# A state-space and attention block on eight cores: the step sizes of the gates stage made twice in row groups, the second direction's convolutions on VectorE, weights loaded early, the sort head in parts

## The chip, the cores and the metric

One Trainium2 chip, eight cores. All cores run one program on their own share of the work and do not talk to each other: cores 0 to 3 compute the first image of the batch, cores 4 to 7 the second. The metric is the device time of the slowest core in microseconds (us), one launch. Engines are TensorE (PE, its weight loads PEld), VectorE (DVE), ScalarE (ACT), GpSimd (POOL) and SyncE (SP, which here issues every DMA).

## The reference

Two images of 256 channels by 2304 tokens go through a state-space layer, an attention layer and a mixture of eight experts. What matters here is the beginning of the first layer:

```
x_norm = layernorm(x_tok) * g + b
xp = silu(dwconv(in_proj(x_norm)))                    # 256 channels, 4 taps
scores = ((xp @ xproj[:16].T) @ dtproj.T + b) @ imp.T
rank_i = 0.5 + sum_j sigmoid(score_i - score_j)       # soft rank of each of 2304 tokens
x_sorted[floor(rank)] += x_norm * (1 - frac);  x_sorted[floor(rank)+1] += x_norm * frac
xz = m_in_proj(x_sorted)                              # 1024 rows: x part, z part
for direction in (forward, backward):                 # backward: tokens flipped
    u = silu(dwconv(x part, 4 taps) + conv_b)         # 512 channels
    xd = xproj @ u                                    # 16 ranks, 16 B rows, 16 C rows
    delta = softplus(dtproj @ xd[:16] + dt_b)         # the step sizes
    h = scan(exp(delta*A), delta*B*u);  y = h.C + D*u
```

After it come the scan itself, an output projection, causal attention with 128 heads of width 2, and the experts. Everything is float32 except the attention scores.

## The kernel before

Every core runs the same six stages one after the other, with a barrier of all engines between them: sort, gates, scan, projection, attention, experts. The orders are written out by hand: each engine has its own instruction list, and semaphores tie them. The change touches the first two stages only.

**Sort stage (`sort_stage`).** Its head turns x into tokens (PE transposes), stores them to `xtok`, takes means and variances on DVE, normalises (L444), turns the result back (L225, evacuated by DVE L449 and ACT L330 into `xnT`), multiplies with `w_in` (L245, ten column chunks, channel half by channel half), and copies the chunks into `padded` (ACT L343). The 4-tap convolution is one ACT pass (first tap, L345) and three DVE passes (L454) over each half's 2304 columns; `conv` lies over the memory of `tok`, so ACT waits for `xtok_out` first. Silu (L349) follows, then scores as a row (L259) and once more as columns (L264, 36 one-column matmuls). Meanwhile POOL applies gain and bias to `xn` (L420), and DVE splits weights and tokens into high and low parts (L461, L463). Then ACT runs 18 sigmoid passes that sum to ranks (L362), and PE sorts by matrix products (L277, L294).

**Gates stage (`gates_stage`).** First SP loads six small weight tensors and the engines wait for them. Tiles are numbered n = 0 to 7: direction d = n // 4, channel tile t = n % 4, each 128 channels by 2304 tokens. `ON_PE` names the (direction, tile) pairs whose convolution is done by PE with diagonal weight matrices (L712): (0,3), (1,2), (1,3). The others (`TAPPED`) take a first tap on ACT (L797) and three taps on DVE (L916). `xd` of direction 0 comes from L765, of direction 1 from `rows_chunk` (L719). `steps(n)` is the product with `w_dt` over 16 rows, 384 columns at a time into six banks (L752). ACT reads each half twice from those banks, as absolute value into `e` (L844) and as relu into `big` (L850), both with the bias column; then come exp (L853), square (L858) and log (L862). DVE makes a correction in four passes (L937 to L945), adds relu (L948) and multiplies by u (L951). PE turns the product (L738), ACT copies it (L833), and SP stores it. `sides(n)` and `turns(n - 1)` give the order of the extra work.

## Time and profile before

| | |
|---|---|
| median of 3 runs | 2383.85 us (2381.78 to 2391.23) |
| profiled execution | 2386.6 us |
| its span, slowest core (core 7) | 2384.8 us; the cores 2364.5 to 2384.8 |
| busy over the span | PE 77%, ACT 76%, DVE 56%, POOL 47% |

The time is the span and about 2 us around it. The page's busy shares are averages over six stages, so the stretches of the first two have to be read alone: the sort stage is 0 to 294 us and the gates stage 299 to 555 us of the span. One row of the timeline view is a run of equal instructions: start, duration together, engine, line, operation, out<-in, shape, count, and in brackets the idle time of the engine before it and what ended it. PE writes two records for one float32 matmul.

### The profile page before, as it was taken

The page shows a single profiled execution, that of the slowest core. Times are in us where ns is not written, and L with a number is a line of the kernel's source. Part 1 is how long each engine was busy: PE and PEld are TensorE (multiplying, and loading weights), DVE is VectorE, ACT ScalarE, POOL GpSimd, SP SyncE. Part 2 cuts the span into 40 slices and gives each one's busy share as a digit, 9 for nine tenths or more (in the row PEclk, how much of TensorE's full clock was granted, in tenths as well). Part 3 has the DMA queues.
Part 4 walks back from the last instruction along what each step waited for, and adds up shares of the span by engine and source line. Part 5 has one row for each costly group of instructions (what it writes and reads, how often), then busy time and mean ns, then how long its engine had stood idle before and what let it go on. Part 6 is the DMA issues. An engine that isn't in the chain of part 4 may idle for free. (4 is left out here: it accounts for less than half of the span.)

```text
span 2384.8 us, 44872 instructions; the slowest of 8 cores (2364.5 to 2384.8 us)
## 1 busy us (share of the span) xinstructions
PE 1841.4 (77%) x17954; PEld 1114.9 (47%) x17954; DVE 1336.0 (56%) x1414; ACT 1806.9 (76%) x2587; POOL 1111.9 (47%) x1571
## 2 busy tenths in 40 slices
PE   5689987854777776776777593888888888869998
PEld 3479934332444343344443371233333333338998
DVE  5576374575999999999999474100000000034675
ACT  3576365785999999999999145899999999943211
POOL 3000000003999999999999413555555555520000
PEclk8689978755999999999999895999999999987999
DMA  3001121448535352645551414000000000011221
GB/s 111 0 1 40 41 88 65 153 137 201 120 72 128 67 127 71 151 101 139 124 129 54 132 40 147 22 26 25 27 26 25 25 25 26 25 44 36 72 71 46
DMA packets 100048, 176.52 MB, mean 74 GB/s; under 512 B 14096, under 2 KB 63656, under 8 KB 97600
## 3 DMA queue, kind: packets, MB, share of 16 engines
q1 hardware_dynamic: 99840, 173.64, 26.3%
q8 instruction: 143, 2.34, 0.4%
q14 instruction: 65, 0.53, 0.1%
HBM read 119.79 MB, written 52.94 MB: 72 GB/s over the span
## 5 line engine op out<-in xcount | busy, mean ns | idle before, releaser
L1298 POOL TENSOR_TENSOR s_hc<-s_h,s_crep 128x768 f32<-128x768 f32 x384 | 702.1, 1850 | 561.4 <-DVE s_h L1338 550.8
L1910 ACT ACTIVATE s_probs<-s_ps 128x1536 f32<-128x1536 f32 (+1 forms) x512 | 623.1, 1369 | 25.4 <-PE s_ps L1950 25.3
L1197 PE MATMUL s_ps<-s_ident,s_scaled 128*128 128x128 f32 x2304 | 353.2, 294 | 233.3 <-DVE s_h L1338 210.7
L1900 POOL TENSOR_TENSOR s_probs<-s_probs,s_mask 128x96 f32<-128x96 f32 (+2 forms) x1152 | 344.9, 325 | 301.4 <-ACT s_probs L1910 301.4
L1338 DVE TENSOR_TENSOR_SCAN s_h<-s_decay,s_carry,s_ps 128x768 f32<-128x768 f32 x256 | 450.4, 1796 | 16.9 <-ACT s_decay L1270 5.5
L1197 PEld LDWEIGHTS s_ps<-s_ident,s_scaled 128*128 128x128 f32 x2304 | 266.7, 148 | 403.6 <-DVE s_h L1338 311.3
L1968 PE MATMUL s_ps<-s_probs,vaug 128*3 128x288 f32 (+7 forms) x6912 | 407.5, 337 | 50.7 <-POOL s_probs L1900 50.6
L1231 ACT ACTIVATE s_scaled<-s_duT,s_bT 128x256 f32<-128x256 f32 x995 | 429.9, 514 | 15.3 <-DMA s_duT<-duT 14.5
L1270 ACT ACTIVATE s_decay<-s_delta,s_rates 128x768 f32<-128x768 f32 x384 | 357.4, 942 | 15.7 <-DVE s_h L1338 12.4
L1930 DVE COPY s_y<-s_ps 128x288 f32<-128x288 f32 x64 | 29.3, 457 | 593.2 <-PE s_ps L1968 593.2
L1950 PE MATMUL s_ps<-s_q,s_k 21*128 21x288 bf16 (+8 forms) x3456 | 192.0, 252 | 81.7 <-ACT s_probs L1910 39.4
L1950 PEld LDWEIGHTS s_ps<-s_q,s_k 21*128 21x128 bf16 x3456 | 85.8, 93 | 327.1 <-ACT s_probs L1910 238.6
L1338 DVE TENSOR_TENSOR_SCAN s_h<-s_decay,s_ps 128x768 f32<-128x768 f32 x128 | 219.5, 1741 | 18.6 <-ACT s_decay L1270 9.0
L1968 PEld LDWEIGHTS s_ps<-s_probs,vaug 128*3 128x3 f32 x6912 | 116.1, 84 | 148.9 <-issue 73.9
L1209 PE MATMUL s_ps<-s_hc,s_strip_sum 128*32 128x384 f32 x1536 | 180.0, 543 | 4.3 <-POOL s_hc L1298 3.0
L2196 ACT ACTIVATE s_hidden<-s_ps,s_b 128x576 f32<-128x576 f32 x64 | 47.5, 744 | 137.4 <-PE s_ps L2157 137.4
L277 PE MATMUL s_ps<-s_hat_parts,s_xn_high 128*128 128x384 f32 x432 | 119.3, 360 | 21.1 <-DVE s_hat_parts L517 21.1
L277 PEld LDWEIGHTS s_ps<-s_hat_parts,s_xn_high 128*128 128x128 f32 x432 | 83.4, 205 | 26.9 <-DVE s_hat_parts L517 15.6
L2157 PE MATMUL s_ps<-s_xsplit,expert_high 128*128 128x288 f32 x512 | 93.0, 306 | 1.7 <-ACT s_hidden L2196 1.1
L1309 DVE TENSOR_SCALAR s_scaled<-s_duT,s_bT 128x256 f32<-128x256 f32 x157 | 73.5, 476 | 19.6 <-DMA s_duT<-duT 19.6
L2157 PEld LDWEIGHTS s_ps<-s_xsplit,expert_high 128*128 128x128 f32 x512 | 78.9, 197 | 2.8 <-DVE s_acc L2284 1.4
L277 PE MATMUL s_ps<-s_hat_parts,s_xn_low 128*128 128x384 f32 x216 | 76.6, 354 | 0.0
(229 smaller groups left out, 2330.0 us busy)
## 6 DMA issues: line engine op xcount, KB each, us to landing
s_delta<-delta SPq DMA_DIRECT2D x96, 384.0 KB, 11.7
expert_raw<-in_W_dram SPq DMA_DIRECT2D x16, 1024.0 KB, 7.7
s_k<-kparts SPq DMA_DIRECT2D x128, 81.0 KB
u<-s_u SPq DMA_DIRECT2D x8, 1152.0 KB, 6.2
delta<-s_big SPq DMA_DIRECT2D x8, 1152.0 KB, 6.1
duT<-xpad SPq DMA_DIRECT2D x16, 576.0 KB, 4.1
s_duT<-duT SPq DMA_DIRECT2D x12, 768.0 KB, 8.3
s_crep<-bc SPq DMA_DIRECT2D x96, 96.0 KB, 3.7
```

Source lines behind the costliest of these rows:

```text
L277: last = nc.tensor.matmul(ps[:, 2 * (t % 2) + a, 0:SORT_COLS], lhsT.bitcast(FP32R), rhs.bitcast(FP32R), start=(k == 0 and i == 0), stop=(k ...
L1197: last = nc.tensor.transpose(drive(n)[:, k * P:(k + 1) * P], scaled[:, octet % 2, k, i, :, :].rearrange("p s c -> p (s c)"), ident[:, :])
L1209: last = nc.tensor.matmul(ps[STRIP * g:STRIP * (g + 1), 2 * j + c, 0:HALF], strip_sum[:, :], hc[:, quad % 2 * QUAD + g, c * HALF:(c + 1) * ...
L1231: act.activation(dst, src, ACT.Identity, scale=by).then_inc(scaled_act, 1)
L1270: act.activation(decay[:, n % DECAYS, :], delta[:, q % 4, g, :], ACT.Exp, scale=rates[:, d, rate:rate + 1]).then_inc(decayed, 1)
L1298: pool.tensor_tensor(hc[:, n % RING, :], h[:, n % RING, :], crep[:, m, :], ALU.mult).then_inc(weighted, 1)
L1338: dve.tensor_tensor_scan(h[:, n % RING, :], decay[:, n % DECAYS, :], drive(n), before, ALU.mult, ALU.add).then_inc(scanned, 1)
L1900: last = pool.tensor_tensor(corner, corner, kept, ALU.mult)
L1910: act.activation(probs[:, n % PROBS, :, 0:width], ps[:, at:at + UNIT_BANKS, 0:width], ACT.Exp, scale=HEAD_DIM ** -0.5).then_inc(probs_done, 1)
L1950: last = nc.tensor.matmul(ps[:, UNIT_BANKS * (n % 2) + b, c:c + cols], k[rows, s, kt * P:(kt + 1) * P], q[rows, s, q0:q0 + cols], start=Tr ...
L1968: last = nc.tensor.matmul(ps[32 * i:32 * i + 3, Y_BANK + half, at:at + cols], vaug[:, GANG * gang + i, kt, :], probs[:, (gang * PER + m) % ...
L2157: last = nc.tensor.matmul(ps[:, 2 * (j % H_SLOTS) + half, 0:OWN_HALF], w1(part, s, a, j), xsplit[:, part_x, a, half_cols(half)].bitcast(FP ...
```

## The change

- **Sort head.** The product with `w_in` goes chunk by chunk over both halves (`IN_ORDER`), so the convolution, silu and the score row can go in three parts of 1022, 1024 and 258 columns. On DVE the three taps of the two halves alternate. The score columns are turned from the finished row by 18 one-row transposes instead of 36 matmuls. Gain and bias of `xn` move from POOL to DVE. DVE normalises before it waits for the weights, and the small products for the score weights move behind the transposes. ACT loads the sigmoid table once the row is there.
- **Weights early.** `load_gates` issues the gates stage's weights in the sort stage, between the sort weights and the store of `xtok`. There are 22 DMAs now instead of 6: `w_xp` and `w_dt` stand three times, in the row groups at 0, 32 and 64, and the bias of the step sizes is a 17th row of `w_dt`, loaded in 12 one-row pieces.
- **Step sizes.** `xd` has 128 rows: the 16 ranks three times with a row of ones behind each, the B and C rows from 96. The three thirds of each half of a step product go to three row groups and three banks. Each half is made twice, for abs into banks 2 to 4 (`for_abs`) and for relu into banks 5 to 7 (`for_relu`). ACT reads only the abs copy. DVE does relu and sum in one pass out of PSUM, in halves, and the product with u in halves. `e` has three slots, and `big` is gone.
- **Convolutions.** Only (0,3) is left on PE; (1,2) and (1,3) go to DVE as well, so seven tiles are tapped before DVE's first tile. All five chunks of direction 1's `xd` are made in `sides(2)`.

PE in the gates stage, from the last direction-0 `xd` products on, before (L752 steps, L712 diagonal convolution, L728 B rows, L738 turns, L719 `xd` of direction 1):

```order
L752 MATMUL s_ps<-s_xd,s_w_dt 128x384 x12
L712 MATMUL s_ps<-xpad,s_diagonal 128x512 x16
L712 MATMUL s_ps<-xpad,s_diagonal 128x256 x4
L752 MATMUL s_ps<-s_xd,s_w_dt 128x384 x6
L728 MATMUL s_ps<-s_ident,s_xd 128x48 x18
L712 MATMUL s_ps<-xpad,s_diagonal 128x512 x16
L712 MATMUL s_ps<-xpad,s_diagonal 128x256 x4
L738 MATMUL s_ps<-s_ident,s_work 128x128 x18
L752 MATMUL s_ps<-s_xd,s_w_dt 128x384 x6
L719 MATMUL s_ps<-s_u,s_w_xp 48x512 x8
```

The same engine and place after (L779 steps, L760 B rows, L771 turns, L751 `xd` of direction 1):

```order
L779 MATMUL s_ps<-s_xd,gate_w_dt 128x384 x18
L760 MATMUL s_ps<-gate_ident,s_xd 128x16 x18
L779 MATMUL s_ps<-s_xd,gate_w_dt 128x384 x3
L771 MATMUL s_ps<-gate_ident,s_work 128x128 x9
L779 MATMUL s_ps<-s_xd,gate_w_dt 128x384 x3
L771 MATMUL s_ps<-gate_ident,s_work 128x128 x9
L779 MATMUL s_ps<-s_xd,gate_w_dt 128x384 x6
L751 MATMUL s_ps<-s_u,gate_w_xp 128x512 x16
L751 MATMUL s_ps<-s_u,gate_w_xp 128x256 x4
L779 MATMUL s_ps<-s_xd,gate_w_dt 128x384 x3
```

The two diagonal convolutions are gone, the turns come in two lots of nine, and one whole block of 20 products (L751) stands in front of the step product that DVE needs for the second half of tile 1.

DVE in the sort head, before (L449 `xnT`, L454 taps, L461/L463 splits, L471 score columns):

```order
L449 TENSOR_SCALAR s_xnT<-s_ps,s_gain 128x512 x2
L454 SCALAR_TENSOR_TENSOR xpad<-s_chan,s_convw,xpad 128x2304 x6
L461 TENSOR_SCALAR s_min_parts<-s_w_min 128x2048
L463 TENSOR_TENSOR s_min_parts<-s_w_min,s_min_parts 128x2048
L461 TENSOR_SCALAR s_xn_high<-xpad 128x4608
L463 TENSOR_TENSOR s_xn_low<-xpad,s_xn_high 128x4608
L471 TENSOR_SCALAR s_scol<-s_ps,s_score_bias 128x18
```

And after (L481 gain and bias, L489 taps, L494/L496 splits, L507 score columns):

```order
L474 TENSOR_SCALAR s_xnT<-s_ps,s_gain 128x512 x2
L481 TENSOR_TENSOR xpad<-xpad,s_gain_rows 128x4608 x2
L489 SCALAR_TENSOR_TENSOR xpad<-s_chan,s_convw,xpad 128x1022 x6
L489 SCALAR_TENSOR_TENSOR xpad<-s_chan,s_convw,xpad 128x1024 x6
L489 SCALAR_TENSOR_TENSOR xpad<-s_chan,s_convw,xpad 128x258 x6
L494 TENSOR_SCALAR s_min_parts<-s_w_min 128x2048
L496 TENSOR_TENSOR s_min_parts<-s_w_min,s_min_parts 128x2048
L494 TENSOR_SCALAR s_xn_high<-xpad 128x4608
L496 TENSOR_TENSOR s_xn_low<-xpad,s_xn_high 128x4608
```

The two gain passes stand ahead of the taps, and the copy of the score columns (L507), which releases the first rank pass, stays behind all four splits.

The diff, cut to its core:

```diff
+        PARTS_OF = [(0, 2), (2, 4), (4, NC)]
+        ENDS_OF = [CHUNKS[last - 1][0] + sum(CHUNKS[last - 1][1:]) - PAD + 1 for _, last in PARTS_OF[:-1]] + [TOKENS]
+        CONV = list(zip([0] + ENDS_OF[:-1], ENDS_OF))
+        IN_ORDER = [(c, e) for c in range(NC) for e in range(CT)]
...
+            load_gates(sp, w, gate_weights, cleared)
             sp.wait_ge(tok_done, PAIRS)
             sp.dma_start(xtok_dram, tok[:, :, :]).then_inc(xtok_out, 16)
...
+            for n, (c, e) in enumerate(IN_ORDER):
+                c0, cn = CHUNKS[c]
+                if n >= 4:
+                    pe.wait_ge(in_done, n - 3)
+                for a in range(CT):
+                    last = nc.tensor.matmul(ps[:, n % 4, 0:cn], w_in[:, a, e * P:(e + 1) * P],
+                                            xnT[:, a, c0:c0 + cn], start=(a == 0), stop=(a == CT - 1))
+                last.then_inc(in_mm, 1)
+                if n == 1:
+                    pe.wait_ge(act_made, DT_IMP)
                     for a in range(CT):
-                        last = nc.tensor.matmul(ps[:, n % 4, 0:cn], w_in[:, a, e * P:(e + 1) * P],
-                                                xnT[:, a, c0:c0 + cn], start=(a == 0), stop=(a == CT - 1))
-                    last.then_inc(in_mm, 1)
-                    n += 1
+                        last = nc.tensor.matmul(ps[:, 5, a * P:(a + 1) * P], w_xp[:, a * P:(a + 1) * P], dt_imp[:, :],
+                                                start=True, stop=True)
+                    last.then_inc(fold_mm, 1)
...
             for n, (c0, cn) in enumerate(CHUNKS):
+                part = sum(end < c0 + cn for end in ENDS_OF)
+                pe.wait_ge(silu_done, CT * (part + 1))
...
+                if n:
+                    turn_scores(n - 1)
+            turn_scores(NC - 1).then_inc(col_mm, 1)
...
+            act.wait_ge(xtok_out, 16)
+            def take_inner(part):
+                for n in range(CT * PARTS_OF[part][0], CT * PARTS_OF[part][1]):
+                    c, e = IN_ORDER[n]
+                    c0, cn = CHUNKS[c]
+                    act.wait_ge(in_mm, n + 1)
+                    act.activation(padded[:, e, 1 + c0:1 + c0 + cn], ps[:, n % 4, 0:cn], ACT.Copy).then_inc(in_done, 1)
+                act.wait_ge(in_done, CT * PARTS_OF[part][1])
...
+            take_inner(0)
             act.wait_ge(fold_mm, 2)
             act.activation(w_score[:, :, :].rearrange("p a c -> p (a c)"), ps[:, 5, 0:CT * P],
                            ACT.Copy).then_inc(act_made, 1)
-            act.wait_ge(dve_made, PADS)
-            act.wait_ge(xtok_out, 16)
...
+            take_inner(1)
+            take_inner(2)
+            silu(0)
+            take_scores(0)
+            silu(1)
+            take_scores(1)
+            take_scores(2)
+            silu(2)
+            take_scores(3)
+            take_scores(4)
 
             act.wait_ge(row_done, NC)
+            act.activation(eps[:, :], eps[:, :], ACT.Sigmoid)
...
-        @block.gpsimd
-        def _(pool):
-            pool.wait_ge(weights_in, 16 * (WEIGHTS + 1))
-            pool.wait_ge(back_mm, CT * NC)
-            for j, op in enumerate((ALU.mult, ALU.add)):
-                if j:
-                    pool.wait_ge(xn_done, 1)
-                pool.tensor_tensor(xn[:, :, :], xn[:, :, :], gain_rows[:, j:j + 1, :].broadcast_to([P, TT, DIM]),
-                                   op).then_inc(xn_done, 1)
...
+            dve.wait_ge(back_mm, CT * NC)
+            for j, op in enumerate((ALU.mult, ALU.add)):
+                if j:
+                    dve.wait_ge(xn_done, 1)
+                dve.tensor_tensor(xn[:, :, :], xn[:, :, :], gain_rows[:, j:j + 1, :].broadcast_to([P, TT, DIM]),
+                                  op).then_inc(xn_done, 1)
+            for part, (first, end) in enumerate(CONV):
                 for k in range(1, TAPS):
-                    ins = dve.scalar_tensor_tensor(conv[:, e, :], padded[:, e, k:k + TOKENS], convw[:, e, k:k + 1],
-                                                   conv[:, e, :], ALU.mult, ALU.add)
-                    if k < TAPS - 1:
-                        step(ins)
-                ins.then_inc(conv_done, 1)
+                    for e in range(CT):
+                        dve.wait_ge(tap_done, CT * part + e + 1)
+                        if k > 1:
+                            dve.wait_ge(taps_in[e], (TAPS - 2) * part + k - 1)
+                        ins = dve.scalar_tensor_tensor(conv[:, e, first:end], padded[:, e, k + first:k + end],
+                                                       convw[:, e, k:k + 1], conv[:, e, first:end], ALU.mult, ALU.add)
+                        ins.then_inc(conv_done if k == TAPS - 1 else taps_in[e], 1)
...
+GROUP = 32
+B_ROW = 3 * GROUP
+CONV_IN, WEIGHTS_IN = 16 * 3, 16 * (4 + 3 + 3 * DT)
+def load_gates(sp, w, weights, cleared):
+    w_xp, w_dt, convw, conv_bias, ident, conv_in, weights_in = weights
+    for dst, src in ((convw[:, :, :], w["m_conv_w"].rearrange("(a p) o k -> p a (o k)", p=P)),
+                     (conv_bias[:, :], w["m_conv_bcol"]), (ident[:, :], w["ident"])):
+        sp.dma_start(dst, src).then_inc(conv_in, 16)
+    rows = w["m_xproj_wT"].rearrange("(a p) e -> p a e", p=P)
+    sp.wait_ge(cleared, 1)
+    for group in range(3):
+        sp.dma_start(w_xp[:, :, GROUP * group:GROUP * group + RANK], rows[:, :, 0:RANK]).then_inc(weights_in, 16)
+        sp.dma_start(w_dt[GROUP * group:GROUP * group + RANK, :], w["m_dtproj_wT"]).then_inc(weights_in, 16)
+        bias_row = w_dt[GROUP * group + RANK:GROUP * group + RANK + 1, :]
+        for t in range(DT):
+            sp.dma_start(bias_row[:, t * P:(t + 1) * P], w["m_dtproj_bcol"][:, t:t + 1].rearrange("p o -> o p"),
+                         allow_slow_non_contiguous=True).then_inc(weights_in, 16)
+    sp.dma_start(w_xp[:, :, B_ROW:P], rows[:, :, RANK:RANK + 2 * STATES]).then_inc(weights_in, 16)
...
-        ON_PE = ((0, 3), (1, 2), (1, 3))
+        E_SLOTS = 3
+        ON_PE = ((0, 3),)
...
-        SIDE_AT = {0: [("conv", (1, 2))], 1: [("b", 0), ("conv", (1, 3))], 2: [("xd", 0)], 4: [("b", 1)]}
+        SIDE_AT = {1: [("b", 0)], 2: [("xd", 0)], 4: [("b", 1)]}
...
+            def steps(n, hf, first):
                 d, t = divmod(n, DT)
+                for c in range(3):
+                    at, row = hf * HALF + c * THIRD, GROUP * c
+                    last = nc.tensor.matmul(banks(first)[:, c, :], w_dt[row:row + RANK + 1, t * P:(t + 1) * P],
+                                            xd[row:row + RANK + 1, d, at:at + THIRD], start=True, stop=True)
+                return last
+            def for_abs(n, hf):
+                d = n // DT
                 pe.wait_ge(xd_done, (d + 1) * NC)
-                for hf in range(2):
-                    if n:
-                        pe.wait_ge(abs_done, 2 * (n - 1) + hf + 1)
-                        pe.wait_ge(relu_done, 2 * (n - 1) + hf + 1)
-                    for c in range(3):
-                        at = hf * HALF + c * THIRD
-                        last = nc.tensor.matmul(banks(hf)[:, c, :], w_dt[:, t * P:(t + 1) * P], xd[0:RANK, d, at:at + THIRD],
-                                                start=True, stop=True)
-                    last.then_inc(dt_mm, 1)
-            pe.wait_ge(conv_in, 16 * 3)
+                if 2 * n + hf:
+                    pe.wait_ge(abs_done, 2 * n + hf)
+                steps(n, hf, ABS_BANK).then_inc(abs_mm, 1)
+            def for_relu(n, hf):
+                if 2 * n + hf:
+                    pe.wait_ge(delta_done, 2 * n + hf)
+                steps(n, hf, RELU_BANK).then_inc(relu_mm, 1)
...
             for n in range(TILES + 1):
-                if n == DT - 1:
-                    pe.wait_ge(relu_done, 2 * (n + 1))
-                    pe.wait_ge(abs_done, 2 * (n + 1))
-                    for c in range(XD_SIDE, NC):
-                        rows_chunk(1, c, 2 + c)
+                if n < TILES:
+                    for_abs(n, 1)
                 if n + 1 < TILES:
-                    steps(n + 1)
+                    for_abs(n + 1, 0)
...
+                if n:
+                    for_relu(n - 1, 1)
+                    for _, i in turns(n - 1)[:TURNS // 2]:
+                        turn(i)
...
-            def main(n):
-                d, t = divmod(n, DT)
-                slot = n % 2
-                for hf in range(2):
-                    act.wait_ge(dt_mm, 2 * n + hf + 1)
-                    if n >= 2:
-                        act.wait_ge(small_done, n - 1)
-                    act.activation(thirds(e[:, slot, half(hf)]), banks(hf), ACT.Abs,
-                                   bias=cols[:, 1, t:t + 1]).then_inc(abs_done, 1)
-                    if n >= 2:
-                        act.wait_ge(delta_out[slot], 16 * (n // 2))
-                        act.wait_ge(du_done, n - 1)
-                    act.activation(thirds(big[:, slot, half(hf)]), banks(hf), ACT.Relu,
-                                   bias=cols[:, 1, t:t + 1]).then_inc(relu_done, 1)
+            def magnitude(n, hf):
+                slot = n % E_SLOTS
+                act.wait_ge(abs_mm, 2 * n + hf + 1)
+                if n >= E_SLOTS:
+                    act.wait_ge(delta_out[slot], 16 * (n // E_SLOTS))
+                act.activation(thirds(e[:, slot, half(hf)]), banks(ABS_BANK), ACT.Abs).then_inc(abs_done, 1)
...
-                dve.wait_ge(relu_done, 2 * n + 2)
-                dve.tensor_tensor(big[:, slot, :], big[:, slot, :], value, ALU.add).then_inc(delta_done, 1)
-                dve.wait_ge(delta_done, n + 1)
                 wait_u(dve, d, t)
-                dve.tensor_tensor(value, big[:, slot, :], u[:, u_slot(d, t), :], ALU.mult).then_inc(du_done, 1)
+                for hf in range(2):
+                    dve.wait_ge(relu_mm, 2 * n + hf + 1)
+                    dve.scalar_tensor_tensor(thirds(e[:, slot, half(hf)]), banks(RELU_BANK), 0.0, thirds(value[:, half(hf)]),
+                                             ALU.max, ALU.add).then_inc(delta_done, 1)
+                    dve.wait_ge(delta_done, 2 * n + hf + 1)
+                    dve.tensor_tensor(value[:, half(hf)], e[:, slot, half(hf)], u[:, d * DT + t, half(hf)],
+                                      ALU.mult).then_inc(du_done, 1)
```

## Rows read from the trace of the kernel before

**Rows 1.** windows view (stretch, duration, busy of each engine, PEclk, DMA share, GB/s).

```profile
0.00:198.00 198.00, 142.15 (x600) 117.31 (x601) 124.99 (x295) 115.21 (x156) 20.09 (x6) 0.75 0.13 38
198.00:294.00 96.00, 95.96 (x554) 95.64 (x552) 51.22 (x142) 45.03 (x84) 0.00 (x0) 1.00 0.09 34
299.00:555.00 256.00, 183.79 (x476) 89.40 (x476) 153.71 (x73) 168.98 (x161) 0.00 (x0) 0.70 0.34 115
```

**Rows 2.** timeline, DVE in the sort head (start, duration, engine, line, operation).

```profile
21.38 0.29 DVE L437 COPY s_w_imp<-s_imp 128x256 f32<-128x256 f32 x1 [1.38 <-DMA s_w_min<-in_m_in_wT_dram]
...
32.30 0.81 DVE L449 TENSOR_SCALAR s_xnT<-s_ps,s_gain 128x512 f32<-128x512 f32 x1 [0.40 <-PE s_ps L225]
44.80 23.35 DVE L454 SCALAR_TENSOR_TENSOR xpad<-s_chan,s_convw,xpad 128x2304 f32<-128x2304 f32 x6 [11.70 <-ACT xpad L345]
68.08 1.22 DVE L461 TENSOR_SCALAR s_min_parts<-s_w_min 128x2048 fp32r<-128x2048 f32 x1
...
74.32 4.96 DVE L463 TENSOR_TENSOR s_xn_low<-xpad,s_xn_high 128x4608 fp32r<-128x4608 f32 x1
```

**Rows 3.** timeline, POOL in the sort head.

```profile
32.63 19.96 POOL L420 TENSOR_TENSOR xpad<-xpad,s_gain_rows 128x4608 f32<-128x4608 f32 x2 [32.18 <-PE s_ps L225]
```

**Rows 4.** timeline, PE in the sort head.

```profile
33.24 18.22 PE L245 MATMUL s_ps<-s_xnT,s_w_in 128*128 128x512 f32 x40
70.46 11.83 PE L259 MATMUL s_ps<-xpad,s_w_score 128*128 128x512 f32 x20 [19.00 <-ACT xpad L349]
82.12 12.89 PE L264 MATMUL s_ps<-s_w_score,xpad 128*128 128x1 f32 x72
```

**Rows 5.** timeline, ACT, the first sigmoid pass.

```profile
96.66 2.21 ACT L362 ACTIVATE xpad<-s_srow,s_scol 128x2304 f32<-128x2304 f32 x1
```

**Rows 6.** timeline, SP issuing loads and the xtok store.

```profile
2.68 2.25 SPq L177 DMA_DIRECT2D s_imp<-in_imp_col_dram  x1
...
17.43 0.33 SPq L179 DMA_DIRECT2D xtok<-xpad  x1
```

**Rows 7.** DMA view, 0 to 60 us (KB, median us from issue to landing).

```profile
xtok<-xpad SPq DMA_DIRECT2D x1, 2304.0 KB, 10.4
```

**Rows 8.** timeline, DVE in the gates stage.

```profile
305.99 23.60 DVE L916 SCALAR_TENSOR_TENSOR s_u<-xpad,s_convw,s_u 128x2304 f32<-128x2304 f32 x9 [1.54 <-ACT s_u L797]
...
541.23 2.56 DVE L951 TENSOR_TENSOR s_work<-s_big,s_u 128x2304 f32<-128x2304 f32 x1
```

**Rows 9.** waits view, DVE, 299 to 549 us (us in total, times, longest us).

```profile
DVE s_work L937 <- ACT s_e L853: 50.7, 6, 18.2
DVE s_work L940 <- ACT s_logw L862: 32.9, 8, 4.3
```

**Rows 10.** timeline, PE in the gates stage.

```profile
422.74 9.44 PE L719 MATMUL s_ps<-s_u,s_w_xp 128*48 128x512 f32 x16
...
441.12 10.52 PE L719 MATMUL s_ps<-s_u,s_w_xp 128*48 128x512 f32 x24 [5.11 <-ACT s_big L850]
...
476.42 4.76 PE L738 MATMUL s_ps<-s_ident,s_work 128*128 128x128 f32 x18 [1.43 <-ACT xpad L822]
484.16 8.01 PE L752 MATMUL s_ps<-s_xd,s_w_dt 16*128 16x384 f32 x12 [2.98 <-ACT s_big L850]
```

**Rows 11.** timeline, ACT over one tile of the gates stage.

```profile
499.43 1.22 ACT L844 ACTIVATE s_e<-s_ps,s_cols 128x1152 f32<-128x1152 f32 x1
...
504.00 1.28 ACT L853 ACT_TABLE_LOAD   x1
505.30 2.12 ACT L853 ACTIVATE s_e<-s_e 128x2304 f32<-128x2304 f32 x1
...
517.18 1.22 ACT L844 ACTIVATE s_e<-s_ps,s_cols 128x1152 f32<-128x1152 f32 x1
```

**Rows 12.** timeline, PE in the attention stage.

```profile
1521.35 0.30 PE L1950 MATMUL s_ps<-s_q,s_k 21*128 21x288 bf16 x3
1521.58 0.40 PE L1968 MATMUL s_ps<-s_probs,vaug 128*3 128x128 f32 x8
```

257 lines of the change are left out of this document (125 added, 132 removed).

## Prediction

> **What bounds the kernel now.** The first view to read is the table by stage, not the page's busy shares, since the barriers put the stages in series and no code after 555 us is touched. Of the span, 0 to 294 us is the sort and 299 to 555 us the gates [rows 1]. The second view is the timeline of the sort head, read as a chain. `xnT` is complete at 33.1 [rows 2], PE multiplies with `w_in` from 33.24 for 18.22 us [rows 4], DVE takes the six taps from 44.80 to 68.15 [rows 2], then come silu, the row products at 70.46 and the 36 column products, 12.89 us [rows 4], and the first sigmoid pass at 96.66 [rows 5]. PE and ACT are busy in the sorting from there on, so the head is worth what it shortens. The reader should see that the chain changes engine five times and that DVE is idle before 44.80 and after 79.3. In the gates stage the waits view comes third: DVE waits 50.7 us for the exponential and 32.9 us for the logarithm [rows 9]. ACT repeats a tile every 517.18 − 499.43 = 17.75 us [rows 11] with hardly a gap, so ACT sets the pace there and DVE (153.7 us busy of 256) follows.
>
> **Sort head.** On DVE the normalisation no longer waits behind the weight copies, 1.38 us [rows 2], so `xnT` is ready at about 32.0. Two gain passes over 4608 columns come next; the nearest row is L463, 4.96 us for that size [rows 2], so DVE reaches the taps at 32.0 + 9.9 = 42.0. PE needs 8 of its 20 products for the first part, 8/20 × 18.22 = 7.3 us, to 39.5, and ACT a copy and a tap pass, about 2 us, so both meet near 42. The taps took 23.35 us for six full passes while POOL was also working until 32.63 + 19.96 = 52.59 [rows 3]; in the gates stage nine of the same passes with POOL idle took 23.60 [rows 8], 2.62 each, so six cost 15.7. That is the value I take, since POOL has nothing left to do here; if POOL was not what slowed them, 23.4 (+7.6) is the other end. Cutting 6 passes into 18 adds 12 fixed parts: two passes of 2.56 [rows 8] against one of 4.96 [rows 2] give 0.16 each, 1.9 in all. Taps end at 42.0 + 17.6 = 59.6. The four splits stand ahead of the score columns and took 68.08 to 79.28, 11.2 us [rows 2]: DVE is free at 70.8. The score path beside them (one silu part of 258 columns, two row products of 11.83/10 = 1.2 us per chunk, two copies, four one-row turns in place of 12.89 us [rows 4]) takes under 8 us from 59.6 and is hidden behind the splits; if it were not, it would cost its excess over 11.2. The first sigmoid pass starts at about 71.2, that is 25.5 earlier. The table load at the front of it is hidden as well.
>
> **The xtok store.** It now stands behind 22 loads on SP's queue, and ACT takes no chunk before it has landed. The store landed 10.4 us after its issue [rows 7]. ACT needs about 4 us (four copies at the 0.81 us of a 512-column PSUM pass [rows 2] and a tap) before DVE's 42.0, so landing after 38, which is an issue after 27.6, slips the head one for one. An issue takes 0.33 us at the least and 2.25 at the most [rows 6]; the thirteen loads between 2.68 and 17.43 took at most 14.75/13 = 1.13 each. I take 0.62, nearer to the low end, since most of the 22 are tiny: 13.7 us from about 15, an issue at 28.6, a slip of up to 1 us. By 1.13 each it would be 24.9, a slip of 12; by 2.25 each 49.5, a slip of 37. With the 1 us the head is worth −25.
>
> What the small loads do can also be put as a rule. By the Trainium skill, "DMA: Bandwidth & Descriptors", the table on where the fixed 2 µs goes, setting up descriptors costs little and the completion takes most of a transfer's fixed time, so many small loads ahead of one large would hardly delay its issue. The same page's rule under its bandwidth table, that transfers under 64 KB are dominated by descriptors, speaks against 22 of them. The row of 0.33 us agrees with the first and the row of 2.25 us for a 1 KB load with the second; by the first the slip is none.
>
> **Gates stage.** DVE becomes the pace. Its wait for weights goes and the first tap pass starts about 2.7 us into the stage. Seven tapped tiles are 21 passes by 2.62 [rows 8], 55.1 us. A tile then costs DVE: one scalar pass, 1.22 for 2048 columns [rows 2], so 1.4 for 2304; three passes at 2.56 [rows 8]; and four half passes at 1.28 plus a fixed 0.1, two of which read PSUM, where the row of 0.81 for 512 columns [rows 2] bounds them at 1.8. I take 1.5 for those two: 14.8 to 15.0, eight times 120. ACT needs 17.75 less the two relu passes of 1.2 and less the bias wait, about 14 to 15, just below. ACT's waits do not vanish at the start, where it also has silus and `xd` copies: a tile's exponential is 1.28 + 2.12 [rows 11] and the logarithm costs as much again; I put 8 us at tile 1 and one wait of 4.3, the longest for a logarithm [rows 9], at two more tiles, 16 in all (0 to 34, eight times 4.3, are the ends).
>
> A new wait is in front of tile 1's second half: PE has all 20 `xd` products of direction 1 ahead of that relu product. Here twenty of them took 9.44 + 10.52 = 20.0 us [rows 10]; about 4 of these lie beside DVE's first half and product with u, so DVE stands for 16, and ACT, which needs `xd` for nothing at that moment, does not. The ends are 17.5 us (all at the 0.88 of the faster row) and 35 (the half clock). Sum: 2.7 + 55.1 + 120 + 16 + 16 = 210; the tail from DVE's last end 543.8 [rows 8] to 555 stays, 11.4: 221 against 256, −35.
>
> PE has room for this only if the three products in three row groups run at the same time. One product of 16 rows by 384 is 8.01/6 = 1.34 us [rows 10]; four sets of three per tile are 5.3 us side by side and 16.0 one after the other, and the turns are 4.76 more [rows 10]: 10 or 20.8 per tile against DVE's 15.0. That groups can run together the attention stage shows: three 21-row products of 288 columns in 0.30 us, with the next product 0.23 after their start [rows 12]. Those are bf16 and mine are float32, so this is evidence, not proof.
>
> A rule that speaks against the change: the Trainium skill, "TensorEngine Tiling (Array Packing)", Key Properties, says that a change of tiling mode drains TensorE. In the attention rows three products in row groups and the following full one are 0.23 us apart with no idle time between. By that figure the 16 extra sets cost nothing; if each switch cost the whole 0.30 us, 16 would add 5 us.
>
> **Clock.** Core 7 had a granted clock of 0.75 to 198 us and 1.00 after it [rows 1]. If the rise stays where it is in time, the sort, 25 us earlier, has 25 us more at the lower clock: up to 25 × 0.25 = 6; if it moves with the work, nothing. I take +3.
>
> **Sum.** Against the profiled execution of 2386.6 us: −25 −35 +3 = 2329.6. That execution is 2.75 above the median of the runs, so I forecast **2327**. The good ends (no xtok slip and 2 us less in the head, 10 to 12 less of ACT waits and `xd` block) give about 2310; POOL's slowdown not being one (+8) and waits of 34 (+18) or a half-clock block give 2342.
>
> **Rivals.**
> - Late xtok. For it: 2.25 us for a 1 KB load; against: the 0.33. A slip of 12 to 37 us gives 2339 to 2364. Chance 0.10.
> - Half-clock `xd` block. For it: the mean clock of the stage is 0.70 [rows 1], and PE is idle ahead of the block; against: 24 records of it took 10.52 here after an idle time of 5.11 [rows 10]. 35 − 20 = +15, 2342. Chance 0.05.
> - Row groups serial, DVE waiting only for PE's turn: 20.8 − 15.0 = 5.8 per tile, eight tiles +46, 2373. This is also the case that the change does not do what it says. For it: no row shows float32 products in row groups together. Chance 0.06.
> - Slower: serial row groups, and DVE held up for each relu set as well, since it has one set of banks only: a set of 4.0 us starts when DVE has read the half before, and of it 1.3 lies beside the product with u, which leaves 2.7, twice per tile: 20.8 + 5.4 = 26.2, eight times 11.2 = +90, 2417. It decides from 15.0 + 57/8 = 22.1 us per tile on. Against it: [rows 12]. Chance 0.04.
>
> **How the numbers follow.** The likeliest case, 2327 with its own range 2310 to 2342, has 0.75. The range over the cases is 2308 to 2360, which leaves out the serial groups (0.10), the worst of the late store and a little below. A difference under 0.5% (12 us) is about what a measurement of this kernel cannot tell from no change. Faster by over that is all but the slower rival and a small rest: 0.93; same 0.03; slower 0.04.
>
> **What would show it.** Head: the first sigmoid pass at 71 and the taps (L489) from 42 with 2.62 us per pair of full widths; a store of `xtok` issued after 28, or ACT idle for it, is the first rival. Gates: three L779 records with nearly one start and about 1.3 us together; 4.0 us is the serial case. A DVE gap of about 16 us before the second half of tile 1 (L997) released by PE, behind L751; tiles 15 us apart later; a stage of 221 us. The forecast is wrong if tiles are over 17 us apart, or if the sort after the first sigmoid pass takes more than 6 us longer than before.

## The result, and the profile after

The changed kernel takes **2349.34 us** (median of 16 runs) against 2387.28 us for the kernel before in the same session. In some executions the cores of one die run at a lower granted clock and take longer; the ratio leaves these out and is 0.9855, with a 95% interval of 0.9822 to 0.9889. That is 35 us faster, between 26 and 42. I had forecast 2327 us, 57 us faster, from a kernel before at 2384. The direction and the two places were right, the size was not: some six tenths of the gain came.

| stretch, mean over the eight cores (us) | before | after | moved | forecast |
|---|---|---|---|---|
| start to the first sigmoid pass | 93.2 | 76.4 | −16.8 | −25 |
| from there to the start of the gates stage | 201.1 | 199.2 | −1.9 | +3 |
| gates stage, to the first scaled activation of the scan | 260.8 | 239.1 | −21.7 | −35 |
| scan, projection, attention | 1562.1 | 1562.5 | +0.4 | 0 |
| experts (last stage) | 256.5 | 260.3 | +3.8 | 0 |

The stretches lie between the start of the span, the first starts of four lines on each core (L398, L946, L1280 and L2140 of the changed kernel) and the end of the span. The mean span fell from 2373.7 to 2337.5 us. The span of the slowest core, from the page of the changed kernel:

```profile
span 2346.0 us, 44829 instructions; the slowest of 8 cores (2329.0 to 2346.0 us)
```

**The head.** First SP and ACT, from the timeline of the changed kernel:

```profile
14.66 3.25 SPq L568 DMA_DIRECT2D gate_conv_bias<-in_m_conv_bcol_dram  x1
...
21.22 3.06 SPq L576 DMA_DIRECT2D gate_w_dt<-in_m_dtproj_bcol_dram  x4
...
32.14 0.50 SPq L185 DMA_DIRECT2D xtok<-xpad  x1
...
40.80 2.07 ACT L356 ACTIVATE s_chan<-s_ps 128x512 f32<-128x512 f32 x4 [8.89 <-DMA xtok<-xpad]
```

The store of `xtok` is issued at 32.14 [rows 6: 17.43] and lands 8.7 us later; ACT is idle for it for 8.89 us. The 22 loads took from 14.15 to 32.10, 0.82 us each where I had put 0.62. This is core 1, the slowest; on the other seven cores the store is issued between 26.73 and 30.15, and the mean of the eight is 29.2. Then DVE, ACT and PE in the same head:

```profile
44.17 7.25 DVE L489 SCALAR_TENSOR_TENSOR xpad<-s_chan,s_convw,xpad 128x1022 f32<-128x1022 f32 x6 [3.21 <-ACT xpad L360]
53.40 9.65 DVE L489 SCALAR_TENSOR_TENSOR xpad<-s_chan,s_convw,xpad 128x1024 f32<-128x1024 f32 x12 [1.97 <-ACT xpad L360]
...
77.57 0.18 DVE L507 COPY s_scol<-s_ps 128x18 f32<-128x18 f32 x1 [3.35 <-PE s_ps L263]
```

```profile
64.00 1.99 ACT L367 ACTIVATE xpad<-xpad 128x1024 f32<-128x1024 f32 x2
69.04 0.69 ACT L372 ACTIVATE s_srow<-s_ps,s_score_bias 128x512 f32<-128x512 f32 x1 [3.05 <-PE s_ps L275]
71.89 0.69 ACT L372 ACTIVATE s_srow<-s_ps,s_score_bias 128x512 f32<-128x512 f32 x1 [2.16 <-PE s_ps L275]
72.47 0.71 ACT L367 ACTIVATE xpad<-xpad 128x258 f32<-128x258 f32 x2
...
78.55 2.20 ACT L398 ACTIVATE xpad<-s_srow,s_scol 128x2304 f32<-128x2304 f32 x1
```

```profile
59.62 3.75 PE L275 MATMUL s_ps<-xpad,s_w_score 128*128 128x512 f32 x4 [6.07 <-ACT xpad L367]
66.04 2.96 PE L275 MATMUL s_ps<-xpad,s_w_score 128*128 128x512 f32 x4 [2.67 <-ACT xpad L367]
...
69.44 2.41 PE L275 MATMUL s_ps<-xpad,s_w_score 128*128 128x512 f32 x4
...
73.24 1.98 PE L275 MATMUL s_ps<-xpad,s_w_score 128*128 128x512 f32 x4 [1.05 <-ACT xpad L367]
...
75.49 1.13 PE L275 MATMUL s_ps<-xpad,s_w_score 128*128 128x256 f32 x4
```

The taps are done at 63.05. They cost 7.25 + 9.65 = 16.9 us of work, 17.6 by the forecast; with POOL idle that is 2.8 us for the columns of a full pass, not the 3.9 of [rows 2]. But the splits do not end last. From the last tap to the score columns at 77.57 it is 14.5 us, against 11.2 us of splits, so DVE waits 3.35 us for PE (3.3 to 4.7 us over the cores). ACT does the silu of the last 258 columns only at 72.47, behind two score copies, though its input was ready at 63. Four of the five chunks of the score row run on PE behind the last tap. And the first chunk (four records, two products) took 3.75 us on a PE that had been idle for 6 us, the fourth 1.98. The windows view gives the granted clock of four short stretches (the last figure but two): the first chunk, the second, a step set (the three products of one half) in a steady tile, and one right behind the `xd` block:

```profile
59.60:63.30 3.70, 3.68 (x4) 1.16 (x4) 3.70 (x8) 0.00 (x0) 0.00 (x0) 0.50 0.00 0
66.10:69.00 2.90, 2.90 (x5) 0.84 (x6) 2.79 (x2) 0.00 (x0) 0.00 (x0) 0.64 0.00 0
474.40:476.10 1.70, 1.70 (x7) 0.51 (x6) 1.70 (x1) 0.49 (x1) 0.00 (x0) 0.50 0.02 7
387.80:388.70 0.90, 0.90 (x8) 0.33 (x7) 0.00 (x0) 0.75 (x2) 0.00 (x0) 1.00 0.00 0
```

At 0.50, the 1.2 GHz level, a chunk is 3.75 us and a set 1.66; at 1.00 the set is 0.92.

**The gates stage.** The waits view of DVE over the stage; [rows 9] are the same view before:

```profile
DVE s_work L987 <- ACT s_logw L900: 23.4, 8, 4.3
DVE s_e L997 <- PE s_ps L779: 22.1, 8, 17.8
...
DVE s_work L984 <- ACT s_e L891: 2.1, 2, 1.8
```

The 50.7 us for the exponential have fallen to 2.1 and the 32.9 us for the logarithm to 23.4, but a new wait of 22.1 us for PE is there, 17.8 of it in one place, the `xd` block in front of tile 1's second relu product:

```profile
388.81 1.36 DVE L997 SCALAR_TENSOR_TENSOR s_e<-s_ps,s_work 128x1152 f32<-128x1152 f32 x1 [17.82 <-PE s_ps L779]
```

```profile
370.28 17.61 PE L751 MATMUL s_ps<-s_u,gate_w_xp 128*128 128x512 f32 x40
387.83 0.92 PE L779 MATMUL s_ps<-s_xd,gate_w_dt 17*128 17x384 f32 x6
```

A steady tile on ACT, from the timeline, with the waits in brackets:

```profile
466.95 2.12 ACT L900 ACTIVATE s_logw<-s_e 128x2304 f32<-128x2304 f32 x1
468.98 0.85 ACT L877 ACTIVATE xpad<-s_ps 128x384 f32<-128x384 f32 x2
470.58 0.49 ACT L877 ACTIVATE xpad<-s_ps 128x384 f32<-128x384 f32 x1 [0.76 <-PE s_ps L771]
470.97 1.12 ACT L886 ACTIVATE s_e<-s_ps 128x1152 f32<-128x1152 f32 x1
473.00 1.13 ACT L877 ACTIVATE xpad<-s_ps 128x384 f32<-128x384 f32 x2 [0.91 <-PE s_ps L771]
474.63 0.49 ACT L877 ACTIVATE xpad<-s_ps 128x384 f32<-128x384 f32 x1 [0.49 <-PE s_ps L771]
476.16 1.13 ACT L886 ACTIVATE s_e<-s_ps 128x1152 f32<-128x1152 f32 x1 [1.03 <-PE s_ps L779]
...
484.19 2.12 ACT L900 ACTIVATE s_logw<-s_e 128x2304 f32<-128x2304 f32 x1
```

From one logarithm to the next it is 17.24 us, hardly less than the 17.75 of [rows 11]. ACT is at work in 14 of them. The other 3.2 us are four short waits for PE. DVE, with 14.6 us of work per tile, waits for the logarithm in every tile.

### The profile page after: what moved, and what is told of

It is laid out like the page before. It is cut to its first block and busy times, and to the rows that moved or that the text cites. A ratio compares the mean times of both kernels' runs of the same rounds, so it can differ in the third digit from the quotient of the medians.

```text
span 2346.0 us, 44829 instructions; the slowest of 8 cores (2329.0 to 2346.0 us)
## 1 busy us (share of the span) xinstructions
PE 1788.9 (76%) x17916; PEld 1084.0 (46%) x17916; DVE 1359.0 (58%) x1448; ACT 1790.2 (76%) x2573; POOL 1093.5 (47%) x1570
## 5 line engine op out<-in xcount | busy, mean ns | idle before, releaser
L2017 PE MATMUL s_ps<-s_probs,vaug 128*3 128x288 f32 (+7 forms) x6912 | 407.9, 338 | 50.7 <-POOL s_probs L1949 50.6
L1280 ACT ACTIVATE s_scaled<-s_duT,s_bT 128x256 f32<-128x256 f32 x995 | 434.5, 531 | 14.1 <-DMA s_duT<-duT 13.1
L1319 ACT ACTIVATE s_decay<-s_delta,s_rates 128x768 f32<-128x768 f32 x384 | 362.7, 959 | 15.1 <-DVE s_h L1387 10.2
L291 PE MATMUL s_ps<-s_hat_parts,s_xn_high 128*128 128x384 f32 x432 | 114.2, 346 | 24.6 <-DVE s_hat_parts L550 24.6
L291 PEld LDWEIGHTS s_ps<-s_hat_parts,s_xn_high 128*128 128x128 f32 x432 | 78.5, 192 | 30.1 <-DVE s_hat_parts L550 19.2
## 6 DMA issues: line engine op xcount, KB each, us to landing
s_delta<-delta SPq DMA_DIRECT2D x96, 384.0 KB, 11.4
```

The costliest lines, as they stand in the source:

```text
L291: last = nc.tensor.matmul(ps[:, 2 * (t % 2) + a, 0:SORT_COLS], lhsT.bitcast(FP32R), rhs.bitcast(FP32R), start=(k == 0 and i == 0), stop=(k ...
L1280: act.activation(dst, src, ACT.Identity, scale=by).then_inc(scaled_act, 1)
L1319: act.activation(decay[:, n % DECAYS, :], delta[:, q % 4, g, :], ACT.Exp, scale=rates[:, d, rate:rate + 1]).then_inc(decayed, 1)
L2017: last = nc.tensor.matmul(ps[32 * i:32 * i + 3, Y_BANK + half, at:at + cols], vaug[:, GANG * gang + i, kt, :], probs[:, (gang * PER + m) % ...
```

## The experiments

All edits start from the changed kernel. Every ratio is to the kernel before in the same session (its median was 2381 to 2394 us, by session), so that it is to be held against the changed kernel's 0.9855. Stage lengths are means over the eight cores, to be held against 239.1 us for the gates stage. For the head, where cores start their input differently, I use the time from the last `xnT` pass on DVE to the score columns (44.5 us in the changed kernel, 59.4 before). On equal code that time differs by up to 4 us between cores with the granted clock (in h_store_first below), so a gain of 1 or 2 us in the mean has to be read core by core.

### Row groups one after the other (g_serial)

```diff
-                    at, row = hf * HALF + c * THIRD, GROUP * c
+                    at, row = hf * HALF + c * THIRD, 0
```

> All three products of a step set read row group 0 instead of groups 0, 32 and 64; the result is the same. Theory 1 (the groups run together, a set takes 1.66 us): a set goes to 3 x 1.34 = 4.0 us, PE needs 16 + 5 = 21 us for a tile against the 17.25 us of the changed kernel, so the gates stage gets 8 x 4 = 30 us longer or more (up to 70 if DVE also waits for the relu sets); time ratio to the changed kernel 1.013 to 1.03. Theory 2 (the groups never ran together, the set is short for another reason): sets stay at 1.66 us and the time stays.

Measured: 2405.19 us, a ratio of 1.0046 (1.0012 to 1.0080) to the kernel before, so slower than before; the gates stage is 289.9 us, 50.8 longer. PE and DVE in a tile:

```profile
474.90 4.20 PE L779 MATMUL s_ps<-s_xd,gate_w_dt 17*128 17x384 f32 x6
```

```profile
488.47 1.36 DVE L997 SCALAR_TENSOR_TENSOR s_e<-s_ps,s_work 128x1152 f32<-128x1152 f32 x1 [10.86 <-PE s_ps L779]
```

The same six records take 4.20 us instead of 1.66, both at a granted clock of 0.50, so the groups do run together, and it is this that makes the change pay. Two tiles take 49.8 us here, 24.9 each, more than PE's own 21: DVE also waits for the relu sets. That is the mechanism of my slower rival, at 24.9 us per tile where it said 26.2.

### What ScalarE does per tile (g_nosquare)

```diff
-                act.activation(square[:, :], e[:, slot, :], ACT.Square, scale=0.5 ** 0.5).then_inc(square_done, 1)
+                act.activation(square[:, 0:1] if n else square[:, :], e[:, slot, 0:1] if n else e[:, slot, :], ACT.Square,
+                               scale=0.5 ** 0.5).then_inc(square_done, 1)
```

> ScalarE squares one column instead of 2304 from the second tile on, so the square of the first tile stands in the later corrections; that part of the computation is left out. Theory 1 (ScalarE sets the tile interval of 17.25 us: 14 us busy and 3.2 us of short waits for TensorE's products): the interval falls by 2.0 us towards DVE's own 14.7, to 15.3, and DVE's waits for the logarithm go from 2.0 to near 0; the gates stage is 12 to 16 us shorter. Theory 2 (DVE's chain or its relu waits set the interval): the interval stays at 17.25 and ScalarE only waits longer.

Measured: 2340.44 us, ratio 0.9809 (0.9722 to 0.9896); gates stage 225.5 us, 13.6 shorter. DVE's first pass of two tiles in a row:

```profile
440.53 1.35 DVE L985 TENSOR_SCALAR s_work<-s_e 128x2304 f32<-128x2304 f32 x1
...
455.85 1.35 DVE L985 TENSOR_SCALAR s_work<-s_e 128x2304 f32<-128x2304 f32 x1
```

15.32 us, as theory 1 had it: ACT's 1.9 us less work per tile come off the interval whole, and its four waits stay as they were. ACT sets the pace of the changed kernel, and DVE waits for it.

### The order of tile 2 (g_xd_split)

```diff
                     for_abs(n + 1, 0)
+                if n == 2:
+                    for_relu(n - 1, 1)
                 for kind, i in sides(n):
...
                     magnitude(n, 1)
+                    if n == 2:
+                        powers(n)
                     for kind, i in sides(n):
...
```

At their old places both are left out for n = 2.

> The relu product for the second half of tile 1 goes ahead of the 20 xd products, and ScalarE makes the exponential, square and logarithm of tile 2 ahead of the five xd copies. Theory 1 (the 17.8 us wait of DVE is only a matter of order in the two queues): DVE does tile 2 while PE makes xd, the wait of 17.8 us goes, and 8 to 14 us come off the stage, since ScalarE's next exponential still stands behind the xd copies. Theory 2 (the work behind xd is what the stage needs anyway): the wait moves to the exponential of tile 3 whole, and under 3 us are won.

Measured: 2344.19 us, ratio 0.9785 (0.9718 to 0.9852); gates stage 228.7 us, 10.4 shorter. The wait of 17.8 us is gone, and one of 6.7 us is at tile 2, where PE has just finished the block:

```profile
394.17 1.36 DVE L1003 SCALAR_TENSOR_TENSOR s_e<-s_ps,s_work 128x1152 f32<-128x1152 f32 x1 [6.69 <-PE s_ps L779]
```

The stage won three fifths of the wait by order alone; the rest came back, mostly as waits in tile 2 (6.7 and 3.6 us).

### Convolutions back on TensorE (g_conv_pe, g_conv_order)

```diff
-        ON_PE = ((0, 3),)
+        ON_PE = ((0, 3), (1, 2), (1, 3))
-        SIDE_AT = {1: [("b", 0)], 2: [("xd", 0)], 4: [("b", 1)]}
+        SIDE_AT = {0: [("conv", (1, 2))], 1: [("b", 0), ("conv", (1, 3))], 2: [("xd", 0)], 4: [("b", 1)]}
...
```

> The convolutions of tiles (1,2) and (1,3) are done by TensorE again, with everything else as in the changed kernel. Theory 1 (moving them to DVE costs, since DVE's 55 us of taps delay its first tile while TensorE and ScalarE wait): DVE starts tile 0 about 9 to 12 us earlier (15.7 us of taps are gone, but the logarithm of tile 0 is ready only 60 us into the stage now and about 50 us at best), and the stage is 3 to 10 us shorter, less what 40 products of TensorE delay. Theory 2 (TensorE and ScalarE have no room): the 20 us of products and 7 us of copies stand in front of the first tiles' step products, and the stage is 5 to 15 us longer.

Measured: 2378.63 us, ratio 0.9942 (0.9913 to 0.9972); gates stage 265.8 us, 26.7 longer. My theory 1 fell, and theory 2 was too small. DVE ends its taps 15 us earlier and then stands (core 0; 25.0 to 31.7 us over the cores):

```profile
347.66 1.36 DVE L981 TENSOR_SCALAR s_work<-s_e 128x2304 f32<-128x2304 f32 x1 [27.77 <-ACT s_e L891]
```

ACT copies five chunks at PE's pace ahead of the first exponential, and both relu products of tiles 0 and 1 stand behind a block of 17 us. Was it only order? The second kernel of this pair takes the powers and the relu products out of that queue.

> As g_conv_pe (tiles (1,2) and (1,3) convolved by TensorE), and in addition the powers of tiles 0 to 2 ahead of the side copies on ScalarE, and the relu products of tiles 0 and 1 ahead of the side products on TensorE. Theory 1 (the 27 us that g_conv_pe lost are only queue order, DVE waiting 27.8 us for the first exponential and 14 us for a relu product): tile 0 starts on DVE 10 to 14 us earlier than in the changed kernel, and the gates stage is 15 to 25 us shorter than there. Theory 2 (two convolutions, 17.3 us of TensorE each, and the xd block have no room beside the tiles): DVE waits as long at tiles 1 and 2 and the stage is 225 to 240 us.

Measured: 2347.41 us, ratio 0.9867 (0.9839 to 0.9896), gates stage 240.5 us. The order gave 25 us back, and tile 0 starts at 45 us into the stage instead of 57. But the waits for PE's relu products are 41 us now: three blocks of 17 us of PE stand among three tiles of 15. What are the convolutions on DVE worth, then? In the order that the kernel has, 27 us (239.1 against 265.8). That 240.5 comes near 239.1 does not make them worth nothing, as the two differ in order as well. The fair partner of g_conv_order is g_xd_split, which has nearly its order with the convolutions on DVE: 228.7 against 240.5, 12 us.

### The turned copies in pairs (g_interleave)

```diff
-                if n >= 2:
-                    for _, i in turns(n - 2)[TURNS // 2:]:
-                        keep_turned(i)
+                for _, i in turns(n - 2)[2:4]:
+                    keep_turned(i)
                 if n < TILES:
                     magnitude(n, 1)
+                for _, i in turns(n - 2)[4:6]:
+                    keep_turned(i)
...
-                    for _, i in turns(n - 1)[:TURNS // 2]:
+                    for _, i in turns(n - 1)[0:2]:
                         keep_turned(i)
```

This is ACT's part. On PE the turns go in pairs too, and each abs product is issued up to a tile earlier, between them; so the run shows what both orders bring together.

> The six turned copies of a tile go in pairs around ScalarE's two abs passes (two before the first, two between them, two behind the second), and TensorE's products in the same order; instructions and counts are the same. Theory 1 (ScalarE's 17.25 us per tile are 14 us of work and 3.2 us of waits for TensorE, since a third turn can start only when the first buffer is copied): the waits fall to about 1 us, the tile interval to 15.0 to 15.8, the gates stage is 10 to 15 us shorter. Theory 2 (the waits only move, since the abs products now stand behind each other): interval 16.5 to 17.3, under 5 us won.

Measured: 2333.89 us, ratio 0.9774 (0.9723 to 0.9824); gates stage 221.2 us, 17.9 shorter. ACT in a steady tile:

```profile
446.67 0.85 ACT L883 ACTIVATE xpad<-s_ps 128x384 f32<-128x384 f32 x2
447.41 1.13 ACT L892 ACTIVATE s_e<-s_ps 128x1152 f32<-128x1152 f32 x1
448.43 0.99 ACT L883 ACTIVATE xpad<-s_ps 128x384 f32<-128x384 f32 x2
450.45 1.13 ACT L892 ACTIVATE s_e<-s_ps 128x1152 f32<-128x1152 f32 x1 [1.04 <-PE s_ps L779]
```

One wait of 1.04 us is left of four. DVE's tiles are 14.96 us apart, which is its own work of 14.6 us and one short wait for PE (0.38); its waits for the logarithm have gone in the steady tiles. This is the interval that I had forecast for the change, reached by the same instructions in another order.

### The store first (h_store_first)

```diff
-            load_gates(sp, w, gate_weights, cleared)
             sp.wait_ge(tok_done, PAIRS)
             sp.dma_start(xtok_dram, tok[:, :, :]).then_inc(xtok_out, 16)
+            load_gates(sp, w, gate_weights, cleared)
```

> The store of xtok is issued ahead of the gates stage's 22 loads; nothing else is changed. Theory 1 (the head waits for the late store: issued at 32.1 us, landed at 40.8, ScalarE idle for 8.9 us before its first chunk): the store is issued near 18 us, lands near 30, the first taps start at 41 instead of 44.2 where the two gain passes end, and the second part's taps follow without the 2.0 us gap; the first rank pass is 3 to 5 us earlier. Theory 2 (DVE's own work sets the head): taps start at 44 all the same and nothing is won.

Measured: the medians (2369.4 us, and 2393.78 before) do not give a ratio, so only the head is read, by the trace. From `xnT` to the score columns it is 43.8 us, 0.7 less than 44.5. Theory 1 fell. DVE's first taps on core 0:

```profile
40.94 7.25 DVE L489 SCALAR_TENSOR_TENSOR xpad<-s_chan,s_convw,xpad 128x1022 f32<-128x1022 f32 x6 [1.12 <-ACT xpad L360]
```

ACT's 8.9 us of idle time lay beside DVE's two gain passes. DVE starts its taps 10.8 us behind `xnT` instead of 11.3. And the last silu and the row products stay as they are, so little of that reaches the end. Core by core, six cores took 44.5 to 45.0 us at a granted clock of 0.81 (window 40 to 50 us), and the other two 41.1 at 1.00; the 0.7 us of the mean is theirs. In the changed kernel the five cores that issued the store earliest against their `xnT` took 43.3 to 44.3, the other three 44.8 to 46.5, at 0.71 to 0.86. So the late store costs up to 2 us on the worst cores, the slowest of the span among them (13.1 us from `xnT` to the first tap), and nothing that shows on the rest.

### The last silu early (h_silu_early)

```diff
             silu(1)
+            silu(2)
             take_scores(1)
             take_scores(2)
-            silu(2)
```

> ScalarE does the silu of the last 258 columns right behind that of the second part, ahead of the score copies 1 and 2; nothing else is changed. Theory 1 (after the last tap at 63 us the score path of 14.6 us, not the splits of 11.2 us, ends last, and 6 us of it is the last silu standing behind two score copies): the last row products follow without gaps and the first rank pass is 2 to 3 us earlier, where the splits take over as the limit (DVE's wait for the score columns, 3.35 us, falls below 1). Theory 2 (TensorE's products at the low clock set the path): under 1 us.

Measured: 2360.3 us, ratio 0.9853 (0.9775 to 0.9932), which tells no change from the changed kernel. The head by the trace is 42.4 us, 2.1 less, which looks like theory 1. But five cores had a granted clock of 1.00 in the window from 40 to 50 us, where the changed kernel had 0.71 to 0.86, and they took 40.5 to 42.4; the two at 0.81 took 43.5 and 43.7, and the last, at 0.83, 45.6. At an equal clock the gain is about 1.1 us, by comb1 below, which has this edit and h_store_first's: its four cores at 0.81 took 43.5 to 43.6 where h_store_first's took 44.5 to 45.0, and its four at 0.98 to 1.00 took 39.8 to 40.7 against 41.1. And DVE still waits for the score columns:

```profile
75.39 0.18 DVE L507 COPY s_scol<-s_ps 128x18 f32<-128x18 f32 x1 [2.99 <-PE s_ps L263]
```

That is on the slowest core. What is left of the path is PE's products, and there theory 2 holds in part: the first two chunks took 3.75 and 3.78 us on that core at a granted clock of 0.50, the fourth 1.98 at 1.00. No run shows the path at the full clock from its start.

### Gain and bias back on GpSimd (h_pool_gain)

```diff
-            dve.wait_ge(back_mm, CT * NC)
-            for j, op in enumerate((ALU.mult, ALU.add)):
...
+            pool.wait_ge(back_mm, CT * NC)
+            for j, op in enumerate((ALU.mult, ALU.add)):
```

> Gain and bias of xn go back to GpSimd, as in the kernel before; nothing else is changed. Theory 1 (DVE and GpSimd get in each other's way: in the kernel before the first full tap pass took 10.2 us beside GpSimd's passes and the others 2.6): GpSimd works until about 51 us, the taps of the first part, started at 44, take 7 us more, and the first rank pass is 4 to 7 us later. Theory 2 (the slow first pass had another cause): the taps keep their 1.2 us each and the first rank pass stays where it is, since DVE waits for xtok until 44 anyway.

Measured: 2360.76 us, ratio 0.9881 (0.9847 to 0.9916). The head is 47.8 us, 3.3 longer, and the taps end 36.1 us behind `xnT` instead of 29.1:

```profile
31.08 19.93 POOL L203 TENSOR_TENSOR xpad<-xpad,s_gain_rows 128x4608 f32<-128x4608 f32 x2 [29.82 <-PE s_ps L234]
```

```profile
42.48 25.15 DVE L490 SCALAR_TENSOR_TENSOR xpad<-s_chan,s_convw,xpad 128x1022 f32<-128x1022 f32 x18 [11.13 <-ACT xpad L367]
```

The 18 tap passes take 25.15 us with POOL at work until 51.0, and 16.9 without: 8.2 us lost in the 8.5 us that the two share. The source view gives the shortest, the median and the longest pass of each line in ns:

```profile
L490 DVE SCALAR_TENSOR_TENSOR xpad<-s_chan,s_convw,xpad x18: 471/1272/9610, 42.5 to 67.2; 128x1022 f32<-128x1022 f32 x6, 128x1024 f32<-128x1024 f32 x6, 128x258 f32<-128x258 f32 x6
```

```profile
L203 POOL TENSOR_TENSOR xpad<-xpad,s_gain_rows x2: 9913/9925/9937, 31.1 to 41.1; 128x4608 f32<-128x4608 f32 x2
```

The loss is in one pass, the first: 9.61 us for work of 1.2, from 42.48 to 1.1 us behind POOL's end. POOL loses nothing: its first pass runs beside an idle DVE and its second beside the taps, and both take 9.9 us. What the move gains at the end is less, 3.3 us: here DVE waits 0 to 1.0 us for PE at the score columns, so splits and score path end together, and in the changed kernel the splits had 3.3 to 4.7 us to spare. The Trainium skill, "GPSIMD Engine Reference", section 1, Specifications, lists the SBUF interfaces as shared with VectorE, with contention where a DVE instruction has two SBUF inputs. A tap pass has two, and this run agrees, with 8.2 us.

### All together (comb1, comb2)

comb1 has the edits of g_interleave, g_xd_split, h_store_first and h_silu_early, and the split of `w_min` moved:

```diff
-            split(min_parts[:, 0, :, :], min_parts[:, 1, :, :], w_min[:, :, :], parts_done, 1)
...
+                    if t == EARLY and k == 2:
+                        split(min_parts[:, 0, :, :], min_parts[:, 1, :, :], w_min[:, :, :], parts_done, 3)
```

> Together: the turned copies in pairs (g_interleave), the order of tile 2 (g_xd_split), the xtok store first (h_store_first), the last silu early (h_silu_early), and the split of w_min moved from the head to the third sort tile. If the gains add: gates stage 239 - 18 - 10 = 211 us or a little more; head 76.4 - 1 - 2 = 73.5, and 72 if the splits ended last; the time 27 to 33 us below the changed kernel's 2349, near 2318. If they overlap (the wait of tile 1 is given back at tile 3): gates stage 217, near 2325.

> As comb1, with tiles (1,2) and (1,3) convolved by TensorE in the order of g_conv_order. If DVE is the limit of the first 58 us of the stage: 8 to 13 us less than comb1, near 2308. If the side products of TensorE stand in front of the step products of tiles 0 to 3 all the same: no gain on comb1 or 5 us more.

Measured: comb1 2328.96 us, ratio 0.9772 (0.9741 to 0.9802); comb2 2335.24 us, ratio 0.9815 (0.9792 to 0.9839). comb1's gates stage is 217.9 us, so 3.3 of the 10.4 us of the new order of tile 2 are left beside g_interleave: the second theory. Its head is 41.9 us by the measure above, and the moved split probably gave 1.4 us back in the sort (200.4 us on the four cores with a granted clock of 0.95 to 0.96, where 198.9 is the figure of the kernels without it). DVE's largest wait in comb1 is still behind the `xd` block:

```profile
393.78 1.36 DVE L1008 SCALAR_TENSOR_TENSOR s_e<-s_ps,s_work 128x1152 f32<-128x1152 f32 x1 [7.58 <-PE s_ps L779]
```

comb2's stage is 228.7 us, 11 more than comb1: with tiles at 15 us the three blocks on PE cost more than DVE's 15 us of taps. That is the worth of the two convolutions on DVE again, 11 us in this order. comb1 and g_interleave beat both kernels and are equal within their intervals; the changed kernel's 0.9855 lies outside both of these intervals, and its own interval just touches that of g_interleave.

## Why the prediction was right or wrong

**Which engine bounds, and where.** Both stretches that I named moved, nothing else did by more than 4 us, and the taps went as worked out: 54.95 us for 21 passes (55.1), 16.9 us in the head (17.6).

**The score path, the step that failed in the head.** I held it to be "under 8 us" and "hidden behind the splits". It took 14.5 us. A small part of it is a plain slip: the 11.83 us of [rows 4] are 20 records, two to a product, so ten products in five chunks of two. That is 1.18 us per product and 2.37 per chunk, and I put 1.2 per chunk. With the right figure the path comes to some 10 us, still below the 11.2 of the splits. The larger part is that I had two chunks behind the last tap and there are four, from 66.04 on: ACT waits for the first chunk (63.41) before it makes the silu that the second needs. To that come the last silu behind two copies, about 1.1 us by h_silu_early and comb1, and a PE that comes out of idle time at a granted clock of 0.50, 3.75 us for the first chunk. Of the 8 us missing on the head, 3.35 are this wait. The others are the later first tap (44.2 for 42.0) and 2 us between the parts, where PE's products for the second part come at 2.1 us for each half of a chunk. In h_store_first, with the store long landed, both waits of DVE are still there on the slowest core, 1.48 for 3.21 and 1.15 for 1.97 us.

**The store of `xtok`.** The issue came 3.5 us after my figure on the slowest core (0.82 us an issue, not 0.62) and 0.6 us after it in the mean of the cores. The slip at the end was 0.7 us in the mean, clock included, and up to 2 on the worst cores, where I had put up to 1. My threshold of 38 us was too early, though: I had not counted that PE's products for the first part were the other thing late (in h_store_first ACT waits 1.0 to 2.5 us for each of them). On the rule that I cited, that setting up descriptors costs little (the Trainium skill, "DMA: Bandwidth & Descriptors", the table on where the fixed 2 µs goes): here the 22 issues took SP 18 us, one of them 3.25 us. So the issue itself, not the landing, is what delayed the store behind them, and the measurement decides.

**ACT per tile, the step that failed in the gates stage.** I counted ACT's work (14 to 15 us, measured 14) and concluded "just below" DVE, "DVE becomes the pace". What it lacked are the hand-overs: 3.2 us of waits per tile for products of PE. Three of them are turns, which cannot start before ACT has freed one of two buffers; the fourth is the abs product, which stands behind turns in PE's queue. With them ACT is at 17.24 us, and still sets the pace. The kernel before showed such waits already, in the tile that I had read as one with "hardly a gap": of its 17.75 us ACT was busy for 16.1.

```profile
514.53 1.13 ACT L833 ACTIVATE xpad<-s_ps 128x384 f32<-128x384 f32 x2 [0.76 <-PE s_ps L738]
516.15 1.13 ACT L833 ACTIVATE xpad<-s_ps 128x384 f32<-128x384 f32 x2 [0.49 <-PE s_ps L738]
```

So the waits went from 1.25 us to 3.2 while the work fell from 16.1 to 14. g_nosquare and g_interleave show it from both sides: 1.9 us less work or 2.2 us fewer waits on ACT bring the interval to 15.3 and 15.0, near DVE's own 14.6. By g_interleave it is worth 17.9 us over the stage. The waits are about as long as PE's products are at a granted clock of 0.50 (0.84 us for a turn of three transposes, 1.66 for a set); how much of them would stay at 1.00 no run shows. In the terms of my sum, on the slowest core: DVE waits 25.5 us for ACT where I had put 16, 17.8 for the `xd` block for 16, and 4.3 in other relu products that I had put at nothing; its own work is 8 × 14.6 = 117 us for 120. That is 12 of the 13 us missing.

I had written that the forecast is wrong if tiles are over 17 us apart. They are 17.24 apart: by my own sign this step failed, though the total lies in its range.

**The `xd` block.** Forecast 16 us, measured 17.8, in the place that I had named; the block took 17.61 us, the 17.5 of the faster end.

**Row groups.** A set took 1.66 us at the granted clock of 0.50 and 0.92 at 1.00; I had put 1.34. Serial groups make this kernel slower than the one before, at 24.9 us per tile, where my deciding point was 22.1. The slower rival was thus a real one, and [rows 12] spoke rightly against it. The drain between tiling modes that the Trainium skill speaks of ("TensorEngine Tiling (Array Packing)", Key Properties) costs nothing that the trace shows, at the starts of the runs and the modelled ends. PE in the changed kernel, a set, nine turns on the full array and a set again:

```profile
470.40 1.66 PE L779 MATMUL s_ps<-s_xd,gate_w_dt 17*128 17x384 f32 x6
471.98 2.53 PE L771 MATMUL s_ps<-gate_ident,s_work 128*128 128x128 f32 x9
474.44 1.66 PE L779 MATMUL s_ps<-s_xd,gate_w_dt 17*128 17x384 f32 x6
```

Each starts 0.07 to 0.08 us before the modelled end of the one ahead.

**Clock.** I took +3 us for a sort that comes earlier. The sort after its first pass took 199 us on every core of the changed kernel and 200 on six cores before (204 on the other two). The term was wrong. The last stage gave 3.8 us back instead, with the same code. On core 0, PE's busy stretch, after and then before (the granted clock is again the last figure but two):

```profile
2200.00:2260.00 60.00, 60.00 (x430) 60.00 (x429) 38.36 (x26) 12.65 (x17) 0.00 (x0) 0.91 0.31 106
```

```profile
2230.00:2290.00 60.00, 60.00 (x452) 60.00 (x451) 41.05 (x29) 14.86 (x20) 0.00 (x0) 1.00 0.31 104
```

430 records against 452 in 60 us, at a granted clock of 0.91 against 1.00. Why the clock is lower there stays open. An earlier start does not explain it: in g_interleave and comb1, which reach that stage earlier still, it is 257 and 258 us long.

**Sum.** The time lies in the range of 2308 to 2360 but above the likeliest case's own 2310 to 2342, in what I had left to the late store. It got there for another reason, so that the range held it is in part luck. The 2342 itself was added up wrongly: +8 and +18 are 2353, and only the half-clock block alone gives 2342. The tail of the gates stage is 555 − 543.8 = 11.2 us, not 11.4, which changes nothing. Of the 21 us that the mean span fell short of −57, 13 are in the gates stage, 8 in the head and 4 in the last stage, less the 5 by which the sort after its first pass did better than forecast.

## What to carry to other kernels

An engine's time per tile is its work and its hand-overs. Where it takes results out of two buffers that another engine fills, count each return trip (0.5 to 1.0 us here, four per tile) before you say which engine is the pace; then look whether other work of the same engine can stand in those gaps, which here brought 18 us without one more instruction. When work is moved off an engine, look at what stands behind it in the queue: the convolutions were worth 27 us in one order and 11 to 12 us in a better one. To price a move, change the place alone and keep the order. And check a mean of a row by what its count counts, records or products.

## What the runs showed of the hardware

- Three float32 products of 17 rows in three row groups take 1.66 us together and 4.20 us in one group, a factor of 2.5, at the same place in the program and the same granted clock of 0.50.
- SP's issue of a small load is not free: mostly 0.5 to 0.8 us each in a row of 22, one of 1.55 and one of 3.25 us. Where the long one falls differs from core to core.
- A DVE pass with two SBUF inputs stands nearly still while GpSimd makes a tensor-tensor pass that began before it: 8.2 us lost in 8.5, all in one pass of 9.61 us. GpSimd's own passes keep their 9.9 us.
- The granted clock differs from core to core in equal code, and the time with it. In h_store_first the sort after its first pass took 216 us on two cores at a mean of 0.79 (window 76 to 276 us), 205 on four at 0.87 and 199 on two at 0.95 to 0.96; the last stage took 280 us on two at 0.77 and 0.78 and 258 to 259 on the others at 0.91 to 0.92. Cores of one die differ in this way. A change of 10 us is read from its stage first and from the total second.
